# Second-attention query heads in another order, keys projected once, and the second attention one step later

**Profile.** One profiled execution on the slowest core, in us unless ns is written; L12 is line 12 of the kernel. 1 busy time (PEld: TensorE's weight loads), 2 busy tenths in 40 slices (PEclk: granted clock), 3 DMA queues, 4 the chain that ended last, 5 costly groups with the idle time before them and its releaser, 6 DMA issues.

```text
span 324.5 us, 6947 instructions; the slowest of 8 cores (318.5 to 324.5 us)
## 1 busy us (share of the span) xinstructions
PE 282.8 (87%) x2360; PEld 240.9 (74%) x2360; DVE 201.2 (62%) x665; ACT 211.7 (65%) x810; POOL 93.3 (29%) x113
## 2 busy tenths in 40 slices
PE   8699989788999999999999999999889898857500
PEld 8598978577887867888897888897767766746400
DVE  2346566564354654644437347358879699959776
ACT  3468786387798777869866776697667787332300
POOL 1032151013135203114432322243504355323300
PEclk9899999799999999999999999999999999999965
DMA  6998530300000020000001000000000000000000
GB/s 110 226 204 282 210 96 20 98 2 0 2 2 13 8 97 2 1 2 2 1 19 65 2 2 1 0 3 2 1 2 12 23 0 3 32 0 3 32 0 32
DMA packets 8962, 13.10 MB, mean 40 GB/s; under 512 B 1888, under 2 KB 3424, under 8 KB 8928
## 3 DMA queue, kind: packets, MB, share of 16 engines
q1 hardware_dynamic: 8928, 12.67, 14.2%
HBM read 11.61 MB, written 1.05 MB: 39 GB/s over the span
## 4 chain that ended last, share of the span: by engine, by line
PE 62%; DVE 20%; issue 7%; ACT 4%; DMA 3%; POOL 2%; SPq 1%; POOLq 0%; DVEq 0%; ACTq 0%
PE bank_qk L310 15%; PE bank_y L315 10%; PE bank_scores L374 6%; PE bank_hc L384 5%; PE bank_scores L315 4%; PE bank_hc L310 4%; DVE p_sb L832 3%; PE bank_y L310 3%; PE bank_pt L468 3%; PE bank_qk L444 3%; DVE charge L871 3%; DMA pT<-in_weights 3%; DVE mem L879 2%; DVE bn L729 1%; PE bank_pv L485 1%
## 5 line engine op out<-in xcount | busy, mean ns | idle before, releaser
L640 ACT ACTIVATE p_sb<-p_sb,negmax 128x128 f32<-128x128 f32 x128 | 49.6, 391 | 8.7 <-DVE negmax L832 8.7
L979 POOL TENSOR_TENSOR h_lo<-h_sb,h_hi 128x256 fp32r<-128x256 f32 x32 | 25.4, 795 | 102.9 <-ACT h_hi L669 102.9
L948 POOL TENSOR_TENSOR vn<-v_sb,rsum 128x256 f32<-128x256 f32 x32 | 22.7, 710 | 107.7 <-DVE rsum L773 103.2
L590 ACT ACTIVATE e_sb<-bank_scores,negmax 128x128 f32<-128x128 f32 x128 | 45.5, 373 | 3.2 <-DVE negmax L767 3.1
L832 DVE CUSTOM_DVE_ANT_0 p_sb<-bank_scores,tbias 128x128 f32<-128x128 f32 x128 | 29.4, 285 | 24.5 <-PE bank_scores L315 20.5
L972 POOL TENSOR_TENSOR p_sb<-p_sb,rsum 128x512 f32<-128x512 f32 x32 | 34.3, 1072 | 3.4 <-DVE rsum L840 2.3
L767 DVE TENSOR_REDUCE negmax<-bank_scores 128x4 f32<-128x512 f32 x32 | 22.0, 688 | 12.0 <-PE bank_scores L374 11.7
L374 PE MATMUL bank_scores<-q_sb,k_sb 64*128 64x128 f32 x256 | 23.1, 299 | 5.4 <-ACT k_sb L581 3.6
L315 PE MATMUL bank_y<-wpj_hi,h_lo 128*128 128x256 f32 x64 | 21.0, 327 | 7.4 <-POOL h_lo L979 7.4
L590 ACT ACTIVATION_READ_ACCUMULATOR e_sb<-bank_scores,negmax 128x1 f32 x128 | 26.9, 210 | 0.0
L310 PE MATMUL bank_qk<-x_hi,wqk_lo 128*128 128x256 f32 x112 | 25.0, 304 | 1.6 <-DVE q_lo L822 1.0
(11 more groups left out here) (168 smaller groups left out, 802.7 us busy)
## 6 DMA issues: line engine op xcount, KB each, us to landing
pT<-in_weights SPq DMA_DIRECT2D x5, 256.0 KB, 6.8
x_raw<-in_xT SPq DMA_DIRECT2D x4, 256.0 KB, 4.6
c_raw<-in_cT SPq DMA_DIRECT2D x4, 256.0 KB, 3.0
x<-in_weights SPq DMA_DIRECT2D x4, 256.0 KB, 5.5
x_res<-in_x SPq DMA_DIRECT2D x4, 256.0 KB, 2.8
out<-mem SPq DMA_DIRECT2D x4, 256.0 KB, 2.0
y_sb<-in_weights SPq DMA_DIRECT2D x3, 256.0 KB, 7.2
vb_sb<-in_v_b SPq DMA_DIRECT2D x4, 128.0 KB, 9.4
```

Source lines behind the costliest of these rows:

```text
L590: last = act.activation(e_sb[:, i % 2, hh, b, :], SS[:, hh, b * P:(b + 1) * P], ACT.Exp, bias=negmax1[:, i % 2, n:n + 1], accum_out=sums1[ ...
L640: last = act.activation(p_sb[:, j % 2, h, :], p_sb[:, j % 2, h, :], ACT.Exp, scale=-1.0, bias=negmax2[:, j % 2, h:h + 1], accum_out=sums2[ ...
L948: pool.tensor_tensor(vn[:, i % 2, :, :].rearrange("p b (h d) -> p b h d", h=2), v_sb[:, i // 2 % 2, :, i % 2 * P:(i % 2 + 1) * P].rearrang ...
L979: pool.tensor_tensor(h_lo[:, k % 2, :], h_sb[:, k % 2, :], h_hi[:, k % 2, :].bitcast(F32), ALU.subtract)\
```

**Starting point.**

| what | value |
|---|---|
| median time (3 runs) | 327.41 us (326.69 to 328.52) |
| profiled execution, its own time | 327.0 us |
| span of the slowest core in it | 324.5 us (cores 318.5 to 324.5) |
| TensorE (PE) busy | 282.8 us, 87% |
| ScalarE (ACT) busy | 211.7 us, 65% |
| VectorE (DVE) busy | 201.2 us, 62% |
| GpSimd (POOL) busy | 93.3 us, 29% |
| mean granted TensorE clock of the slowest core | 0.968 |

**Computes.**

```python
x = layernorm(x + self_attention(x))          # 16 heads, softmax, projection
# cross-attention, the part that the change is about
q = (x @ Wq).reshape(B, S, 16, 16)            # 16 query heads
k = (ctx @ Wk).reshape(B, S, 4, 16)           # 4 key heads, each serves 4 query heads
v = (ctx @ Wv).reshape(B, S, 4, 16)
scores = q @ repeat(k, 4).T * 16 ** -0.5 + time_bias + mask_bias
x = layernorm(x + (softmax(scores) @ repeat(v, 4)).reshape(B, S, 256) @ Wo)
# feed-forward and spikes
y = relu(x @ W_fc.T) ** 2 @ W_proj.T
mem = 0; spikes = 0
for _ in range(5):
    mem = 0.9 * mem + y - (mem > 1)
    spikes += mem > 1
x = layernorm(x + spikes / 5)
```

**Modification.** The query heads are laid out so that tile `t` holds two of the four query heads of every key head. The key projection, repeated for 2 heads instead of 4, then fills one tile of 128 rows which serves both query tiles: `keys` has 2 products instead of 4, its copies are half as wide, and the keys get two buffers. In the step loop the transposes of x1, the second attention's scores and everything behind them have a lag one greater; keys stay at lag 9 and queries at lag 10, but now near the end of the step, and the loop has 62 steps instead of 61. The remaining lag numbers of the vector engine go up by one in the same way.

```diff
-ALL_STEPS = 61
+ALL_STEPS = 62
...
-        wq2_sb, wk2_sb = sb("wq2_sb", [DC, D]), sb("wk2_sb", [DC, D])
+        wq2_sb, wk2_sb = sb("wq2_sb", [DC, D]), sb("wk2_sb", [DC, P])
...
-        kz_hi, kz_lo = sb("kz_hi", [2, DC, T], F32R), sb("kz_lo", [2, DC, T], F32R)
+        kz_hi, kz_lo = sb("kz_hi", [2, 2, T], F32R), sb("kz_lo", [2, 2, T], F32R)
...
-                for t in range(DC):
-                    for c in range(DC):
-                        last = pe.matmul(QK[:, t * T:(t + 1) * T], wk2_sb[:, c, t * P:(t + 1) * P], c_raw[:, c, :],
-                                         start=(c == 0), stop=(c == DC - 1))
+                for c in range(DC):
+                    last = pe.matmul(QK[:, 0:T], wk2_sb[:, c, :], c_raw[:, c, :], start=(c == 0), stop=(c == DC - 1))
...
-                b, jp, t = s // KV, s % KV // 2, s % 2
+                b, t, pair = s // KV, s % KV // 2, s % 2
                 if s == 0:
                     pe.wait_ge(q2_evac, g + 1)
                     pe.wait_ge(kz_evac, g + 1)
                 use_bank("SS", s2_read, j + 1)
                 for kvl in range(2):
-                    rows = slice(kvl * HD + jp * 2 * XD, kvl * HD + (jp + 1) * 2 * XD)
+                    kv = 2 * pair + kvl
+                    rows = slice(2 * XD * kv, 2 * XD * (kv + 1))
                     tok = slice(b * P, (b + 1) * P)
                     last = add_product3(SS[:, kvl, S2_COLS], [q[rows, t, tok] for q in (q2_hi, q2_lo)],
-                                        [k[rows, :, t, tok] for k in (kz_hi, kz_lo)], True, True,
+                                        [k[rows, g % 2, :, tok] for k in (kz_hi, kz_lo)], True, True,
                                         tile_position=(rows.start, 0))
...
-                b, jp = divmod(r, 2)
+                b, t = divmod(r, 2)
...
-                for t in range(DC):
+                for pair in range(KV // 2):
                     for kvl in range(2):
-                        kv = 2 * t + kvl
+                        kv = 2 * pair + kvl
                         rows = slice(2 * XD * kv, 2 * XD * (kv + 1))
                         last = pe.matmul(PV[rows, b * T:(b + 1) * T],
-                                         vpad[:, g % 2, b, kv, XD * (1 - jp):XD * (3 - jp)],
-                                         pT[:, (2 * m + t) % 4, kvl * T:(kvl + 1) * T], start=(jp == 0),
-                                         stop=(jp == 1), tile_position=(0, rows.start), skip_group_check=True)
+                                         vpad[:, g % 2, b, kv, XD * (1 - t):XD * (3 - t)],
+                                         pT[:, (2 * m + pair) % 4, kvl * T:(kvl + 1) * T], start=(t == 0),
+                                         stop=(t == 1), tile_position=(0, rows.start), skip_group_check=True)
...
                 turn(scores_self, n, 1)
-                turn(queries, n, 10, STEPS)
                 turn(context_self, n, 2)
-                turn(ffn_down, n, 23)
-                turn(x2_transposed, n, 21, STEPS)
-                turn(heads_out, n, 20, STEPS, 1)
-                turn(weights_T, n, 12)
+                turn(x1_transposed, n, 10, STEPS)
+                turn(ffn_down, n, 24)
+                turn(x2_transposed, n, 22, STEPS)
+                turn(heads_out, n, 21, STEPS, 1)
+                turn(weights_T, n, 13)
                 turn(qk_proj, n, 0)
                 turn(attn_out, n, 2)
-                turn(scores_x, n, 10)
+                turn(scores_x, n, 11)
                 turn(keys, n, 9, STEPS)
+                turn(queries, n, 10, STEPS)
                 turn(values_and_times, n, 5, STEPS)
-                turn(ffn_up, n, 21)
-                turn(heads_out, n, 17, STEPS, 0)
-                turn(weighted_values, n, 13, 2)
-                turn(x1_transposed, n, 9, STEPS)
+                turn(ffn_up, n, 22)
+                turn(heads_out, n, 18, STEPS, 0)
+                turn(weighted_values, n, 14, 2)
                 turn(v_proj, n, 0, 2)
...
-                act.wait_ge(s2_mm, past(UNITS * g))
+                act.wait_ge(s2_mm, past(UNITS * (g - 1)))
                 for jl in range(2):
-                    last = act.mul(kz_hi[:, jl, :, :], QK[:, :].rearrange("p (t k) -> p t k", t=DC),
-                                   kmask_sb[:, jl:jl + 1])
+                    last = act.mul(kz_hi[:, g % 2, jl, :], QK[:, 0:T], kmask_sb[:, jl:jl + 1])
...
                 turn(values_copy, n, 6, STEPS)
-                turn(x1_copy, n, 10, STEPS)
-                turn(output_copy, n, 20, STEPS, 1)
+                turn(output_copy, n, 21, STEPS, 1)
                 turn(distances, n, 6, STEPS)
-                turn(exponentials_x, n, 11)
-                turn(queries_copy, n, 10, STEPS)
+                turn(exponentials_x, n, 12)
                 turn(time_log, n, 7, STEPS)
                 pieces_turn(weight_hi, n, 1, 1)
                 turn(context_part, n, 2)
-                turn(x2_part, n, 21, STEPS)
+                turn(x1_copy, n, 10, STEPS)
+                turn(x2_part, n, 22, STEPS)
                 turn(exponentials_self, n, 1)
-                turn(y_copy, n, 30, STEPS)
-                turn(hidden_part, n, 22)
+                turn(y_copy, n, 31, STEPS)
+                turn(hidden_part, n, 23)
                 turn(qk_copy, n, 0)
-                turn(output_copy, n, 17, STEPS, 0)
-                turn(rsqrt_guess, n, 20, STEPS, 1)
-                turn(weights_copy, n, 12)
+                turn(output_copy, n, 18, STEPS, 0)
+                turn(rsqrt_guess, n, 21, STEPS, 1)
+                turn(weights_copy, n, 13)
                 turn(rsqrt_guess, n, 9, STEPS, 0)
                 turn(next_x_part, n, 7, STEPS)
                 turn(keys_copy, n, 9, STEPS)
+                turn(queries_copy, n, 10, STEPS)
                 pieces_turn(weight_hi, n, 0, 0)
-                turn(relu, n, 21)
-                turn(rsqrt_guess, n, 35, STEPS, 2)
+                turn(relu, n, 22)
+                turn(rsqrt_guess, n, 36, STEPS, 2)
...
-                    last = dve.scalar_tensor_tensor(kz_lo[:, jl, :, :], QK[:, :].rearrange("p (t k) -> p t k", t=DC),
-                                                    kmask_sb[:, jl:jl + 1], kz_hi[:, jl, :, :].bitcast(F32), ALU.mult,
-                                                    ALU.subtract)
+                    last = dve.scalar_tensor_tensor(kz_lo[:, g % 2, jl, :], QK[:, 0:T], kmask_sb[:, jl:jl + 1],
+                                                    kz_hi[:, g % 2, jl, :].bitcast(F32), ALU.mult, ALU.subtract)
...
-                turn(queries_rest, n, 10, STEPS)
                 turn(context_rest, n, 2)
...
-                turn(maxima_x, n, 10)
+                turn(maxima_x, n, 11)
...
-                turn(spike_first, n, 30, STEPS)
+                turn(spike_first, n, 31, STEPS)
+                turn(queries_rest, n, 10, STEPS)
                 turn(v_copy, n, 0, 2)
                 turn(keys_rest, n, 9, STEPS)
...
-                turn(weights_normed, n, 11)
-                turn(deltas, n, 2, STEPS)
+                turn(weights_normed, n, 12)
+                turn(deltas, n, 3, STEPS)
...
-                turn(h_rest, n, 21)
+                turn(h_rest, n, 22)
...
-    wk = np.broadcast_to(np.asarray(L0_xattn_Wk).reshape(D, KV, 1, XD), (D, KV, REP, XD)).reshape(D, D)
+    wk = np.broadcast_to(np.asarray(L0_xattn_Wk).reshape(D, KV, 1, XD), (D, KV, 2, XD)).reshape(D, P)
+    wq = np.asarray(L0_xattn_Wq).reshape(D, KV, 2, 2, XD).transpose(0, 2, 1, 3, 4).reshape(D, D)
...
-        "wq2": tiles(L0_xattn_Wq),
+        "wq2": tiles(wq),
```

More of the change, by code:

```diff
@@ L899, in _ @@
             for n in range(ALL_STEPS):
-                turn(queries_rest, n, 10, STEPS)
                 turn(context_rest, n, 2)
-                turn(norm_result, n, 36, STEPS)
+                turn(norm_result, n, 37, STEPS)
                 turn(time_bias, n, 8, STEPS)
[L904 to L908, removed]
@@ L909, in _ @@
-                turn(spike_count, n, 33, STEPS, 3)
-                turn(spike_count, n, 34, STEPS, 4)
+                turn(residual_x, n, 21, STEPS)
+                turn(residual_spikes, n, 36, STEPS)
+                turn(spike_count, n, 32, STEPS, 1)
+                turn(x2_rest, n, 22, STEPS)
+                turn(spike_count, n, 33, STEPS, 2)
+                turn(spike_count, n, 34, STEPS, 3)
+                turn(spike_count, n, 35, STEPS, 4)
                 pieces_turn(weight_lo, n, 1, 0)
@@ L912, in _ @@
                 turn(sums_self, n, 1)
-                turn(sums_x, n, 11)
+                turn(sums_x, n, 12)
                 turn(mask_bias, n, 7, STEPS)
                 turn(residual_self, n, 9, STEPS)
-                turn(maxima_x, n, 10)
+                turn(maxima_x, n, 11)
                 pieces_turn(weight_lo, n, 1, 1)
                 turn(norm_self, n, 9, STEPS)
-                turn(spike_charge, n, 30, STEPS, 1)
-                turn(norm_x, n, 20, STEPS)
```

(21 more changed lines are left out.)

**Estimate beforehand.** The prediction took TensorE to bound the kernel where the change acts: 327.4 - 3.9 (keys) - 1.0 (layer norm wait) + 0.8 (one more step) = 323.3 us, with a range of 320.0 to 326.8 us.

**Effect.** The edit cost 2.0% of the run time.

The changed kernel takes 334.04 us (median of 4 runs, 332.81 to 336.52) against 327.69 us for the kernel before: a ratio of 1.0205 (from all runs, not from the two medians), with a 95% interval of 1.0139 to 1.0270. It is 2% slower; 323.3 us was forecast. A few runs, of the kernel before too, are some per cent longer with the cores of one die at a lower clock (355.9 instead of 327.3 us); ratios, intervals and means leave them out.

What follows compares the result with a forecast made beforehand.

Steps and rivals of the forecast that it cites:

- TensorE bounds the kernel, so 3.9 us of key products leave the path: Key projection on TensorE, four groups: half of the 7.9 us of products go, about 3.9 us gained in full.
- the shorter keys leave it less cover: Wait at the first layer norm: shorter keys cover less of it, counted within that wait's net gain of 1 us.
- 1 us gained at the layer norm, and the clock dip left in place: First layer norm: moved transposes and queries partly hide waits of 1.60 and 0.81 us; 1 us net, clock dip unchanged.
- One more step costs 0.8 us: Step loop: a step with all three parts is split in two, adding idle time but no work; 0.8 us lost.
- two halves of 0.45 us: Idle time of about 0.45 us in a late step, with as much assumed for the early one.
- The slower side that was named: Late steps softmax-chain-bound, extra step 3.5 us, value projections wait 1.5 us in three groups, half keys' gain hidden: 329 us; slower 0.10.

**Why the prediction was wrong.**

**Main cause of the measured outcome.** Moving the second attention's scores and everything behind them by one step, an odd number, put the work that runs every second step (`weighted_values`, 0.64 us), and once in each group a `heads_out` (1.03 us), out of the odd steps, where they had covered VectorE's maxima. TensorE's wait for these maxima rose from 1.8 to 6.7 us, and behind the new waits the clock fell: from 56 to 256 us on all 8 cores instead of 3, with up to 5.1 us at full clock lost on a core instead of 1.7. The last group's new wait for x1, 1.85 us, has the same origin in part. On the slowest core of the two profiled runs the sum is: key products -3.4 us, idle time of TensorE +5.3 us (4.9 of it the wait for the maxima), and +4.3 us for the unchanged work, done more slowly; in all +6.2 us. So the waits took the saving and 1.9 us more, and the lower clock, as far as the slower work is its doing, the other 4.3. Over all runs the slowest core lost 17.3 us to the clock instead of 11.7. With the same tasks moved by two steps instead of one (and the queries by one, since their buffer is read longer), so that the parity is the old one, the kernel took 322.9 us instead of 334.0; with only `attn_out` put into the bare gaps of the odd steps it took 328.4 us.

**"TensorE bounds the kernel, so 3.9 us of key products leave the path": wrong, and the largest single term that failed.** With the keys projected once and nothing else changed the kernel took 328.8 us against 327.3 before, 0.4% slower. The products stood ahead of the wait for the first layer norm; without them that wait grew by 2.6 us over the four groups (in the first from 1.60 to 2.48 us), and the clock fell there on six cores instead of three. In the other direction, issuing them twice in the changed kernel made it faster, 329.5 instead of 334.0 us. The term was also sized at half of 7.9 us, where the rows of the keys fell by 3.4. An engine that is busy 87% of the time bounds the kernel as an average; what is saved ahead of a wait for another engine mostly lengthens the wait. That holds for this order of the tasks and not for the saving as such: with the tasks moved by two steps the kernel was 4.4 us faster than before. The prediction did say that "the shorter keys leave it less cover", but priced it only within the wait's own term, and went on counting the 3.9 us in full.

**"1 us gained at the layer norm, and the clock dip left in place": right in direction for the first group, wrong in sum.** There the wait for x1 fell from 1.60 to 1.23 us, and that for the queries' low part (0.81 us) gave way to one of 0.55 us for a free bank. But the last group got a wait of 1.85 us for x1, since there is no self-attention any more to fill step 34 and the work of step 33 had moved. The waits for x1 rose from 1.9 to 3.1 us, and those of the queries and behind them fell from 1.9 to 0.6: 0.1 us gained instead of 1. With the transposes put behind the feed-forward product and the weights' transposes the kernel took 330.5 instead of 334.0 us. And the dip did not stay in place: on the slowest core the first group's stretch had its full clock again, and the falls came behind the two long new waits instead.

**"One more step costs 0.8 us": the price was the smallest of what the shift brought.** The term looked at which parts share a step, not at what stands between a producer and the task that waits for it. That a step even or odd has different work in it can be read from the lines with `every=2` in the diff: one of two (`weighted_values`) moved, the other (`v_proj`) did not. Its two halves of 0.45 us also add up to 0.9, not 0.8, and the idle share behind them (7.87 of 9.00 us busy) was read from 253 to 262 us, not from the late step that it was used for, where TensorE is busy for 3.45 of 3.48 us. The exact cost of a step was not measured by itself; late steps still take 3.5 us, and a kernel with a further step was the fastest.

**The slower side that was named** (late steps bound by the softmax chain, an additional step at its full 3.5 us, value projections waiting 1.5 us, 329 us) is not what happened. Its own terms give more than it says: 327.4 - 1.95 + 3.5 + 4.5 is 333.5 us, close to the measured 334.0 by luck, since these costs did not come. The late steps are unchanged, and no wait of the value projections for the queries' copies shows among the waits of the changed kernel.

**The clock.** This case's rows: where TensorE was busy for 2.32 and 2.15 us of a 4 us stretch the clock fell to the lower level, where it was busy for 3.17 and 3.01 us of the same stretches it stayed, all on core 1. The busy time of a stretch alone does not decide: in the changed kernel TensorE was busy for 2.32 us of the stretch from 108 to 112 us on core 3 and for 2.31 us on core 6, and in the next stretch the clock was 1.00 on the one and 0.57 on the other; with the key products issued twice, a stretch with 2.77 us busy was followed by 0.57 on one core and by 1.00 on others. The same waits (1.7 and 1.9 us) were followed by a fall on some cores and not on others. The Trainium skill, TensorE: Matmul & The Clock Gate, section "What's actually happening", states that the clock has only two levels, and that the window in which activity is judged runs freely and does not start with the kernel. By that rule a core's luck in where a wait falls would decide; the rows agree so far as the cores differ at equal waits, and the values between 0.5 and 1.0 are means over stretches of 4 us. Since the metric is the slowest of eight cores, a fall on some of them can count as if it came on all: with the keys projected once and nothing moved the mean core lost 1.0 us more to the clock than before over its runs, the slowest 2.5 us.

**What to carry to other kernels.**

Before a shift of a software pipeline, write down for each kind of step (even and odd, first and last group) what stands between each producer on another engine and the task that waits for it: a shift by an odd number moves all work that runs every second step to the other kind. Before counting saved work on the busiest engine as time, look at what that engine does next; if the next thing is a wait for another engine, the saving lengthens the wait. And on TensorE, as here, a longer wait can cost a second time through the clock, so fillers, or an order without bare gaps, may be worth more than fewer products.

**What was not expected of the hardware.**

Adding 3.4 us of products that nobody reads made a kernel 4.6 us faster, of which the waits that they filled explain none (they filled 3.3 us of the 3.4). In the changed kernel single waits of 1.7 and 1.9 us inside a run that is 95% busy (142.5 of 150 us from 100 to 250 us, core 1) were followed, on 6 of 8 cores each, by the lower level of the clock in the next one or two stretches of 4 us. TensorE's rows show it as slower matmuls, not as idle time: 283.7 us busy for less work than the 282.8 us of before.
